# The order of the split gate and up products in the expert stage of a pre-norm attention and mixture-of-experts kernel

**Profile.** One profiled execution on the slowest core, in us unless ns is written; L12 is line 12 of the kernel. 1 busy time (PEld: TensorE's weight loads), 2 busy tenths in 40 slices (PEclk: granted clock), 3 DMA queues, 4 the chain that ended last, 5 costly groups with the idle time before them and its releaser, 6 DMA issues. The chain is left out here.

```text
span 415.7 us, 9758 instructions
## 1 busy us (share of the span) xinstructions
PE 378.5 (91%) x2315; PEld 297.8 (72%) x2316; DVE 313.5 (75%) x1400; ACT 226.4 (54%) x577; POOL 250.5 (60%) x305
## 2 busy tenths in 40 slices
PE   5579989999999999886999999999999999999980
PEld 4346667777777777665678888878888787878860
DVE  3298989999999988876498877776767777776750
ACT  3357767778878888533645444445444444445420
POOL 5179757888888887765745845454545454454430
PEclk9969989999999999967699999999999999999985
DMA  9902112222232111020101211111111111111100
GB/s 231 312 15 65 51 34 71 80 91 91 83 98 88 60 54 36 28 69 29 48 26 54 64 51 54 41 54 39 47 51 60 52 39 48 39 48 35 39 19 6
DMA packets 36883, 25.96 MB, mean 62 GB/s; under 512 B 4711, under 2 KB 34792, under 8 KB 36848
## 3 DMA queue, kind: packets, MB, share of 16 engines
q1 hardware_dynamic: 31840, 16.69, 14.9%
q0 software_dynamic: 4192, 8.66, 6.0%
q10 hardware_dynamic: 816, 0.20, 0.3%
HBM read 16.40 MB, written 9.33 MB: 62 GB/s over the span
## 5 line engine op out<-in xcount | busy, mean ns | idle before, releaser
L512 POOL DMA_INDIRECT out_dram<-outb,rowin x67 | 67.9, 1014 | 96.0 <-DVE outb L1136 72.5
L1117 DVE TENSOR_TENSOR hl<-bank,hh 128x512 fp32r<-128x512 f32 x67 | 46.3, 691 | 49.0 <-ACT hh L659 48.8
L1380 PE MATMUL bank<-wds,hh 128*128 x268 | 73.0, 324 | 1.0 <-DVE outb L1136 1.0
L441 POOL DMA_INDIRECT sorted_rows<-row,place x64 | 62.9, 983 | 17.4 <-issue 16.0
L1329 PE MATMUL bank<-wguh,yh 128*128 x134 | 65.6, 490 | 0.0
L1125 DVE SCALAR_TENSOR_TENSOR hid<-act_g,rowin,bank 128x256 f32<-128x256 f32 x134 | 57.8, 472 | 2.1 <-PE bank L1331 2.0
L653 ACT ACTIVATE act_g<-bank 128x512 f32<-128x512 f32 x67 | 40.0, 598 | 34.6 <-PE bank L1331 34.6
L648 ACT ACTIVATE yh<-bank 128x128 fp32r<-128x128 f32 x67 | 18.5, 277 | 72.6 <-PE bank L1342 72.6
L1380 PEld LDWEIGHTS bank<-wds,hh 128*128 128x128 f32 x268 | 51.2, 191 | 4.2 <-issue 1.2
L1330 PE MATMUL bank<-wgul,yh 128*128 x134 | 54.0, 403 | 0.0
L1331 PE MATMUL bank<-wguh,yl 128*128 x134 | 54.0, 403 | 0.0
(11 more groups left out here) (164 smaller groups left out, 858.4 us busy)
## 6 DMA issues: line engine op xcount, KB each, us to landing
rowin<-sorted_rows SPq DMA_DIRECT2D x67, 68.0 KB, 1.8
xin<-in_L_attn_x_dram SPq DMA_DIRECT2D x16, 256.0 KB, 2.7
xres<-in_L_attn_x_dram SPq DMA_DIRECT2D x16, 256.0 KB
out_dram<-outb,rowin POOLq DMA_INDIRECT x67, 2.3
wgu<-in_L_ffn_gate_w_dram SPq DMA_DIRECT2D x4, 256.0 KB, 6.3
wgu<-in_L_ffn_up_w_dram SPq DMA_DIRECT2D x4, 256.0 KB, 6.0
wd<-in_L_ffn_down_w_dram SPq DMA_DIRECT2D x4, 256.0 KB, 6.2
sorted_rows<-row,place POOLq DMA_INDIRECT x64
```

The lines of the kernel that those rows point to most:

```text
L441: nc.gpsimd.indirect_dma_start(out=scratch, out_offset=bass.IndirectOffsetOnAxis(ap=place[n.buf][:, i:i + 1], axis=0), in_=row[n.buf][:, i ...
L512: nc.gpsimd.indirect_dma_start(out=out_d.rearrange("b s d -> (b s) d"), out_offset=bass.IndirectOffsetOnAxis(ap=rowin[s.buf][:, TOKEN:TOKE ...
L1117: nc.vector.tensor_tensor(hl[n.buf % 2][:, :], ps_ht[:, :], hh[n.buf % 2][:, :].bitcast(F32), ALU.subtract).then_inc(hl_done, 1)
L1380: last = nc.tensor.matmul(ps_out[:, 0:2 * D], hi, wdc, start=c == 0, stop=c == NC - 1)
```

**Starting point.**

| what | value |
|---|---|
| time, median of 3 runs | 416.21 us (415.92 to 416.3) |
| the profiled execution's own time | 417.78 us |
| its span | 415.7 us |
| mean granted TensorE clock | 0.948 |
| TensorE busy | 378.5 us, 91% of the span |
| VectorE busy | 313.5 us, 75% |
| ScalarE busy | 226.4 us, 54% |
| GpSimd busy | 250.5 us, 60% |
| TensorE busy, 240 to 270 us | 29.86 of 30.00 us, granted clock 1.00 |
| TensorE busy, 270 to 300 us | 29.66 of 30.00 us, granted clock 1.00 |
| gate and up matmuls of line 1329 (two a slot), 240 to 400 us | 106 |
| step of the first slot (slot 0): its first gate product | 196.51 us |
| the last transposes of `hid` | 400.60 us |

**Computes.**

```python
# x: 16 x 512 x 128, float32
x = x + attention(layernorm(x), W)         # per batch: q, k, v; triu of the scores, zeros masked; softmax; @ v
# layernorm again, then a feed-forward part with 4 groups of 2 experts:
macro = sigmoid(xf @ macro_w)              # the top group of 4 is taken
micro = sigmoid(einsum('td,gde->tge', xf, micro_w))   # both experts of a group, normalised
h   = silu(einsum('td,edf->tef', xf, gate_w)) * einsum('td,edf->tef', xf, up_w)   # 128 -> 256 for each expert
out = einsum('te,tef,efd->td', w, h, down_w)          # 256 -> 128
x = x + out
```

**Patch.** Before, the three gate matmuls of a slot stand together ahead of the transposes of `hid`, and the three up matmuls together behind them. After, the two gate matmuls that read `yh` stand ahead of the transposes; behind them stand the two up matmuls that read `yh`, then the gate matmul that reads `yl`, which now carries `g_ready`, then the up matmul that reads `yl`, which carries `u_ready`. Number, shapes and operands of the matmuls are the same.

```diff
-            def split_matmul(out, hi, lo, whi, wlo, start, stop):
-
-                nc.tensor.matmul(out, hi, whi, start=start, stop=False)
+            def upper_rows(out, hi, whi, wlo):
+                nc.tensor.matmul(out, hi, whi, start=True, stop=False)
                 nc.tensor.matmul(out, hi, wlo, start=False, stop=False)
-                return nc.tensor.matmul(out, lo, whi, start=False, stop=stop)
+
+            def lower_rows(out, lo, whi):
+                return nc.tensor.matmul(out, lo, whi, start=False, stop=True)
+
+            def weight(w, g, v):
+                return w[:, bass.ds(g, 1), v * EF:(v + 1) * EF].rearrange("p g f -> p (g f)")
...
                     b = s.buf % 2
-                    split_matmul(ps_g[b][:, :], yh[b][:, :], yl[b][:, :],
-                                 wguh[:, bass.ds(g, 1), 0:EF].rearrange("p g f -> p (g f)"),
-                                 wgul[:, bass.ds(g, 1), 0:EF].rearrange("p g f -> p (g f)"),
-                                 True, True).then_inc(g_ready, 1)
+                    upper_rows(ps_g[b][:, :], yh[b][:, :], weight(wguh, g, 0), weight(wgul, g, 0))
...
                                                    ident[:, :])
                     last.then_inc(hT_ready, 1)
                 if slot_live(s, 0):
-                    split_matmul(ps_u[b][:, :], yh[b][:, :], yl[b][:, :],
-                                 wguh[:, bass.ds(g, 1), EF:2 * EF].rearrange("p g f -> p (g f)"),
-                                 wgul[:, bass.ds(g, 1), EF:2 * EF].rearrange("p g f -> p (g f)"),
-                                 True, True).then_inc(u_ready, 1)
+                    upper_rows(ps_u[b][:, :], yh[b][:, :], weight(wguh, g, 1), weight(wgul, g, 1))
+                    lower_rows(ps_g[b][:, :], yl[b][:, :], weight(wguh, g, 0)).then_inc(g_ready, 1)
+                    lower_rows(ps_u[b][:, :], yl[b][:, :], weight(wguh, g, 1)).then_inc(u_ready, 1)
```

**Outcome.** The edit cost 18.0% of the run time.

| what | before | after |
|---|---|---|
| time, median | 416.06 us (415.55 to 416.3, 4 runs) | 490.39 us (489.91 to 492.92, 4 runs) |
| ratio | | 1.1801, 95% interval 1.1757 to 1.1844 |
| span of the profiled execution | 415.7 us | 487.9 us |
| TensorE busy | 378.5 us, 91% | 384.0 us, 79% |
| granted TensorE clock, 240 to 390 us | 1.00 | 1.00 |

What follows compares the result with a forecast made beforehand. The prediction took TensorE and an equally long second loop as bounds before, and a closed loop of 4.12 us a slot after. Against 3.02 us that adds 1.10 us over 67 slots: 416.2 + 74 = 490 us, range 480 to 502.

Steps and rivals of the forecast that it cites:

- a second loop of 2.88 us: Expert stage before the change: hl, hid, transposes, hh, next hl take 2.88 us a slot, just as long as TensorE's work.
- The silu was outside that loop: ScalarE's act_g hung only on gate products ahead of the transposes; after, it waits for them and hh waits behind it.
- The new loop: From the transposes through last gate product, act_g, hh, hl and hid to the next transposes: 4.12 us a slot.
- 1.10 us more a slot: Loop of 4.12 us against a mean period of 3.02 us; over 67 slots 74 us more.
- they might lose less: The first slots, at half clock and waiting for other things, may lose less than the 1.10 us a slot.
- TensorE would idle about 1.1 us a slot: TensorE's work, under 3 us a slot, no longer binds, so it idles about 1.1 us in each slot.
- a clock that falls in those gaps: A TensorE clock falling in the new gaps would add more time; chance a tenth.
- Not slower if `hh` did not wait behind the silu: If act_g came early enough, TensorE's unchanged work would set the slot: 416 us; faster 0.02, within 0.2% 0.02.

**Why the prediction was right.**

The main cause: the change puts the gate product that releases the silu behind the transposes. ScalarE does the silu of a slot ahead of `hh` of the slot before, so `hh`, then `hl`, `hid` and the next transposes all wait for it, and the next transposes hold back the next gate product. This closed loop is 4.12 us long against 2.99 us for a slot before, and the kernel went from 416.06 to 490.39 us. With ScalarE's two instructions swapped and TensorE's changed order kept, the kernel took 423.21 us.

- **Before, TensorE's work and a second loop of 2.88 us (`hl`, `hid`, transposes, `hh`, next `hl`) are about equally long.** Held. With one of the products taken out of the kernel before, 0.23 us of TensorE's work in each slot, only 2.5 of the 15 us came back. A TensorE that is busy 91% of the span was not the only limit.
- **The silu was outside that loop and is now inside, with `hh` behind it.** Held, but for a tenth of a microsecond. `hh` started 1.98 us behind the transposes in the changed kernel and 0.70 us behind them with the swap. Before, the silu did hold `hh`, but little: in about every other slot `hh` came 0.77 to 0.79 us behind the transposes and not 0.68 to 0.73. The same swap on the kernel before gained 1.6 us.
- **The new loop is 0.96 + 0.51 + 0.50 + 0.62 + 0.61 + 0.92 = 4.12 us** (transposes to the last gate product, to the silu, to `hh`, to `hl`, to `hid`, to the next transposes). Each term was a distance from start to start in the kernel before. After, in the turn that was read, they are 0.97, 0.53, 0.49, 0.63, 0.61 and 0.91, and the mean slot is 4.118 us. The likely reason why old distances could be added is that each was the reaction of an engine that had been waiting, or the length of an instruction ahead of it; the place of the silu alone was new.
- **1.10 us more a slot, over 67 slots 74 us.** The mechanism is right, but that the sum of 490 fell within 0.4 us of 490.39 is luck, as errors in its parts cancelled. The slot of before is 2.986 us, not 3.02 (160 us divided by 53 counted slots is coarse at its ends), so a slot lost 1.13 us, and the 60 steady slots lost 67.9 us where 66 were counted. The other seven lost 4.4 us where 7.7 were counted, as the prediction allowed that they might lose less: in the kernel before the first six slots were slow too, with 3.38 us each and a TensorE clock of 0.50 from 195 to 205 us. The two profiled executions are thus 72.2 us apart. The medians are 74.3 us apart, mostly because the profiled one of before took 417.78 us against a median of 416.06.
- **TensorE would idle about 1.1 us a slot, and a clock that falls in those gaps has a chance of a tenth.** The gap is there, 68.4 us ahead of the transposes of 67 slots, so 1.02 us each. The clock did not fall: granted 1.00 from 220 to 450 us.
- **Not slower if `hh` did not wait behind the silu.** This was named as the strongest way to be wrong, with 416 us. It is what the swap brings about, and it gave 423.21 us, not 416: a loop of 3.04 us through the silu to `hid` stays, which that sentence left out.

The Trainium skill, page "TensorE: Matmul & The Clock Gate", section "Architectural detail: the array is 16× 32×32, not 1× 128×128", says that ScalarE's and VectorE's queues are strictly first in, first out. The trace agrees: in the changed kernel `hh` never passed the waiting silu. In all 67 slots it started 0.49 us or more behind it, though with the swap it needed only 0.70 us behind the transposes and here it came 1.98 us behind them.

How the time grows with the place of the gate product that releases the silu; the mean slot is taken over the 60 slots from slot 6 to slot 66:

| last gate product of a slot stands | mean slot | time |
|---|---|---|
| ahead of the transposes (before) | 2.986 us | 416.06 us |
| first behind them | 3.654 us | 457.48 us (one run) |
| behind them and two up products (the change) | 4.118 us | 490.39 us |
| behind them and three up products | 4.350 us | 504.76 us |

Two products between cost 0.464 us, one 0.232 us, which is the distance of products in a row. TensorE's own work sets none of this: with the last up product left out of the changed kernel it took 490.7 us, the same as with it. The changed kernel with the swap is still 7 to 8 us slower than before. Over the 58 slots between the `hl` of slot 6 and that of slot 64 it loses 5.9 us. Of these, 4.0 us lie in the 46 ordinary slots (3.02 us from `hl` to `hl` against 2.93), which fits its loop of 3.04 us through the silu. The other 1.9 us lie in the twelve slots at the turns of the program's loop, which has eight slots in its body. Three things stay open: what costs the time at a turn, whether TensorE's changed order has a small part in these 7 to 8 us, and where the rest of them lies outside the 58 slots.

**What to carry to other kernels.**

In a pipelined kernel with engines that work in program order, draw each engine's order for one slot and look whether the moved signal lies on a path that comes back to itself one slot later; the sum of start-to-start distances around that path is the least length of a slot, whatever the busy shares say. To move a signal behind an instruction that itself waits on the previous slot is to close such a path. When it has happened, look first for an in-order engine that waits on the late signal with ready work behind it: swapping those two may give most of it back. Here the swap gave back 67 of 74 us, and cost nothing on the kernel before.

**What the runs showed of the hardware.**

- The first gate or up product behind a group of transposes reaches ScalarE later than one in a row of products: the silu starts 0.60 us behind the product's start against 0.51 to 0.53. This was seen with `yl` rows, in the kernel with the gate product first behind the transposes. The record of such a product is 0.48 us against 0.40, with `yh` rows in the kernel before (344.14 us) as with `yl` rows there. The Trainium skill, page "Perfetto Trace Analysis", section "Tensor Engine Instruction (MATMUL, LD_WEIGHTS)", says that the profiler's end of a matmul is an estimate and that its semaphore is sent once PSUM has acknowledged the write. The trace fits with this: the silu starts 0.11 to 0.12 us behind the recorded end of the product that releases it (343.45 + 0.40 to 343.96 before, and 342.78 + 0.48 to 343.38 with the gate product first behind the transposes). As that end is an estimate, the acknowledgement itself is not shown by it.
- A record of a 512-column product is 0.40 us long while products in a row start 0.232 us apart (one product more in the loop, 4.350 less 4.118 us). A TensorE that waits for up to 0.17 us behind a product therefore still reads as busy: in the kernel before with one product of each slot left out it read 28.8 to 29.6 of 30 us.
- TensorE's clock stayed at its upper level, 2.4 GHz (granted 1.00), from 240 to 390 us, with TensorE busy 22.1 to 22.9 of 30 us in the changed kernel, and 20.3 to 21.5 of 30 with a product left out.
